# Second mixture of experts: tiles of 256 rows with one expert become two half tiles of 128 rows with an expert each

## The chip, the cores and the metric

The kernel runs on one core of one Trainium2 chip. The metric is the device time of one execution in microseconds. Times are device times; a profiled execution is one execution recorded by the hardware profiler, with a span from its first to its last instruction.

## What is computed

The reference is a two-layer network over x of 64 x 128 tokens with 128 channels: cross attention, a block with latent attention and a mixture of four experts, a second cross attention, and a second mixture of eight experts. The change touches only the last one:

```python
scores = xf @ router_w.T
top_v, top_i = jax.lax.top_k(scores, 2)
routing_w = jax.nn.softmax(top_v, axis=-1)
for e in range(8):
    w_e = jnp.sum(jnp.where(top_i == e, routing_w, 0.0), axis=-1)
    h = jax.nn.gelu(xf @ expert_w1[e].T, approximate=False)
    out = out + h @ expert_w2[e].T * w_e[:, None]
```

There are 8192 tokens, each goes to two experts, so 16384 rows are to be multiplied by 128 x 512 and 512 x 128 weights of an expert that is known only at run time.

## The kernel before

The stages run one after the other: two narrow attentions, the first mixture (`mixture`), the wide attention (`wide_attention`), the second mixture (`experts`). While the wide attention runs, `Routing` ranks its tokens and scatters each token's normalized row, its place and its routing weight to a buffer in DRAM, `e1_rows`, one region of rows per expert. The `Tables` class (`te1_` tiles) then works out, on DVE, how these regions are cut into tiles: `which` holds the expert of each tile and `start` its first row. A tile is 256 rows (`TS`) of one expert, in two parts of 128 (`SUB`). An expert's last tile is filled up with empty rows, so the program has room for the worst case, `tile_count(2, 8)` = (16384 + 8 x 255) // 256 = 71 tiles. The tables are made in two parts: `early` (called in the last group of the wide attention) makes the first 40 tiles, which are known to be full, and `count` (at the start of the stage) the rest.

In `experts` the tiles go through a ring of eight buffers (`RING`). The engines do this for a tile, each in its own instruction stream and with semaphores between them:

- SP (`load_tile`, L2721) loads 256 rows into `G`; it waits until the buffer's previous rows have been scattered (`returned`).
- PE (`turn_tile`, L2574) transposes the two parts into `pX`; ACT makes the high half `TH` in float16 (L2624) and DVE the rest `TL` (L2671).
- PE (`raise_`) multiplies the upper layer. The 512 hidden channels go in two halves of two blocks of 128; a product is three matmuls in float16 (`product`, L134 to L136: high by high, high by low, low by high). A matmul here has a block of the weights (in `YW`) as its stationary operand and 256 rows of the tile as columns, into `pU`.
- ACT applies the GELU twice (L2631 gives `gh`, L2634 `g32`); DVE makes `gl` (L2679).
- PE (`lower`) multiplies the lower layer: for each of two blocks and each of two parts of rows three matmuls of 128 columns, added up in `pL`.
- DVE multiplies by the routing weight (L2687) and POOL scatters the two parts to their tokens' places in `e1_back` (L2658).

The order on PE for tile k is: transposes of tile k+2, first upper half of k+1, first lower half of k, second upper half of k+1, second lower half of k. The order is written by hand in `tile`. The expert of a tile is in a register, so the column of each weight block in `YW` is worked out in registers right before the matmul that uses it; the program's order shows such an instruction as ISA, and plain additions as REGISTER_ALU.

`tiles` lays the loop out: tiles 0 to 7 written out, then three turns of a loop over eight tiles, then (SP fills empty rows, waits for all rows) three more turns, then the remaining tiles written out (56 to 70, the tail). `entries` loads, before each eight tiles, the next nine expert numbers on PE (L2557), or eight starts on SP, from `which` and `start` into registers.

After the last scatter SP loads the results of all tokens in 16 groups, DVE adds them to X (L2712) and ACT sends X out.

Of the kernel before, what the change touches and what calls it, by code (L numbers as in the profile page):

```python
# [6 lines left out]
F32 = mybir.dt.float32  # L7
# [953 lines left out]
TS, SUB = 256, 2  # L961
ROW = 132
# [8 lines left out]
def tile_count(choices, experts):  # L971

    return (choices * NB * P + experts * (TS - 1)) // TS

# [251 lines left out]
class Tables:  # L1226
# [4 lines left out]
    EARLY = 40  # L1231

    def __init__(self, nc, c, ctx):
        self.nc, self.c, self.E = nc, c, E1
        self.K, M = tile_count(2, E1), NB * P // TS
        assert self.EARLY <= ((NG - 4) * TG * 2 - E1 * (TS - 1)) // TS
# [10 lines left out]
        self.inclusive, self.number = sb("inclusive", [P, E1, E1], F32), sb("number", [P, tile_count(2, E1), 1], F32)  # L1247
        self.counts, self.more = sb("counts", [P, E], F32), sb("more", [P, E, M], F32)
# [6 lines left out]
        self.empty = sb("empty", [P, SUB, ROW], F32)  # L1255
        self.own, self.cleared, self.brought = sem("own"), sem("cleared"), sem("brought")
        self.counted, self.filled = sem("counted"), sem("filled")
        self.steps_taken = 0

    def bring(self, sp):  # L1260
        for tensor, name in ((self.base8, "base8"), (self.steps, "steps"), (self.inclusive, "inclusive"),
                             (self.number, "number")):
            sp.dma_start(tensor[:], self.c["ins"][name]).then_inc(self.brought, 16)
# [16 lines left out]
    def tiles_of(self, dve, counts):  # L1280
# [4 lines left out]
        self.then(dve, dve.tensor_reduce(out=self.taken[:], in_=self.more[:], op=ALU.add, axis=AX.X))  # L1285

    def up_to(self, dve):
        E = self.E
        self.then(dve, dve.tensor_tensor(self.below[:], self.over(self.taken[:], [P, E, E]), self.inclusive[:], ALU.mult))
        self.then(dve, dve.tensor_reduce(out=self.upto[:], in_=self.below[:], op=ALU.add, axis=AX.X))  # L1290
        self.then(dve, dve.tensor_scalar(self.jump[:], self.taken[:], -float(TS), float(CAP), ALU.mult, ALU.add))

    def entries(self, dve, first, count, spare):
        E = self.E
        past, hop = (spare[:, n * count * E:(n + 1) * count * E].rearrange("p (k e) -> p k e", e=E) for n in (0, 1))
# [6 lines left out]
        self.then(dve, dve.scalar_tensor_tensor(start, number.rearrange("p k o -> p (k o)"), float(TS), start, ALU.mult,  # L1302
                                                ALU.add))
        if first:
            self.then(dve, dve.tensor_scalar(start, start, self.offset[:, 0:1], None, ALU.add))
        dve.tensor_scalar(self.c["which"][:, first:first + count], which, float(E - 1), None, ALU.min)
        self.then(dve, dve.tensor_scalar(self.c["start"][:, first:first + count], start, float(E * CAP), None, ALU.min))

    def early(self, dve, part, spare):

        E, running = self.E, self.c["running"]
        if part == 0:
            dve.wait_ge(self.brought, 16 * 4)
            dve.wait_ge(self.cleared, 3)
            self.then(dve, dve.scalar_tensor_tensor(self.counts[:], running[:, 0, :], -float(TS - 1), self.base8[:, 0, :],
                                                    ALU.add, ALU.subtract))
            self.tiles_of(dve, self.counts)
            self.up_to(dve)
        elif part == 1:
# [5 lines left out]
            self.then(dve, dve.tensor_scalar(self.offset[:], self.done[:, 0:1], float(TS), None, ALU.mult))  # L1325
# [3 lines left out]
    def count(self, dve, spare):  # L1329
# [3 lines left out]
        self.tiles_of(dve, self.counts)  # L1333
        self.then(dve, dve.tensor_tensor(self.taken[:], self.taken[:], self.done[:, :E], ALU.subtract))
        self.up_to(dve)
        self.then(dve, dve.scalar_tensor_tensor(self.jump[:], self.further[:], float(TS), self.jump[:], ALU.mult, ALU.add))
# [3 lines left out]
    def fill(self, sp):  # L1340

        def blank(row):
            sp.dma_start(self.rows_dram[row, :].rearrange("(s p) c -> p s c", s=SUB), self.empty[:]).then_inc(self.filled, 16)
# [6 lines left out]
        blank(slice(self.E * CAP, self.E * CAP + TS))  # L1350
        for row in ends:
            blank(bass.ds(row, TS))
        sp.wait_ge(self.filled, 16 * (self.E + 1))


def wide_attention(nc, c, X, late, late_hi, late_lo, route, tables):
# [5 lines left out]
    with ExitStack() as ctx:  # L1362
# [306 lines left out]
        def _(dve):  # L1669
# [77 lines left out]
            def step(g, p, b, nxt, nxt2):  # L1747
# [29 lines left out]
                if g[0] is None and g[1] == NG - 1 and b < 3:  # L1777
                    tables.early(dve, b, Qh[:, 1 - p].rearrange("p k t -> p (k t)").bitcast(F32))
# [131 lines left out]
def mixture(nc, c, X, S, second, parts, out=None):  # L1910
# [12 lines left out]
    with ExitStack() as ctx:  # L1923
# [11 lines left out]
        inclusive, number = sb("inclusive", [P, E1, E1], F32), sb("number", [P, tile_count(2, E1), 1], F32)  # L1935
# [544 lines left out]
def experts(nc, c, X, parts, out, route, tables):  # L2480
# [3 lines left out]
    K = tile_count(NR, E)  # L2484
    M = NB * P // TS
    rows_dram, back = c[f"{tag}_rows"], c[f"{tag}_back"]
    with ExitStack() as ctx:
# [11 lines left out]
        gh, gl, g32 = sb("gh", [P, 4, 2, TS], F16), sb("gl", [P, 4, 2, TS], F16), sb("g32", [P, 2, 2, TS], F32)  # L2499
# [4 lines left out]
        pU = pb("pU", [P, 4, 2, TS])  # L2504
# [21 lines left out]
        split = Tables.EARLY // RING - 1  # L2526
# [27 lines left out]
        def entries(engine, tensor, k, count):  # L2554

            src = tensor[0:1, k[1]:k[1] + count] if k[0] is None else tensor[0:1, bass.ds(at(k), count)]
# [3 lines left out]
            return values  # L2560
# [7 lines left out]
        def _(pe):  # L2568
            def turn_tile(k):
                pe.wait_ge(loaded[k[1] % RING], turns(k, 16, 16))  # L2570
# [6 lines left out]
            def raise_(k, half, e):  # L2577
# [90 lines left out]
        def _(dve):  # L2668
# [34 lines left out]
            tables.count(dve, out_rows[:].rearrange("p r s d -> p (r s d)"))  # L2703
# [12 lines left out]
        def _(sp):  # L2716
            def load_tile(k, row, after, nxt, nxt2):
# [3 lines left out]
                sp.dma_start(G[:, r], rows_dram[bass.ds(row, TS), :].rearrange("(s p) c -> p s c", s=SUB)).then_inc(  # L2721
                    loaded[r], 16)
# [15 lines left out]
def build(nc, ins, out):  # L2738
# [3 lines left out]
    with ctx:  # L2742
        def sb(name, shape, dt):
# [18 lines left out]
            "which": sb("which", [P, tile_count(2, E1)], I32), "start": sb("start", [P, tile_count(2, E1)], I32), "small_all": small, "ins": ins,  # L2762
# [43 lines left out]
def shape_constants():  # L2806
# [23 lines left out]
    for what, (_, d) in (("q", q_rows(i)), ("k", k_rows(i))):  # L2830
# [19 lines left out]
            "steps": across(np.arange(NB * P // TS, dtype=f)[None, :] * TS),  # L2850
            "inclusive": across(np.tril(np.ones((E1, E1), f))),
            "number": across(np.arange(tile_count(2, E1), dtype=f)[:, None])}
# [50 lines left out]
```

## Time and profile before

| what | value |
|---|---|
| timed runs | 1818.80, 1819.71, 1823.86 us; median 1819.71 us |
| span of the profiled execution | 1818.3 us; the page lists no other time of that execution, and the median of the runs lies 1.4 us above it |
| PE matmuls | 1468.8 us busy (81%), 22193 instructions |
| PE weight loads | 1100.7 us (61%) |
| DVE | 1324.1 us (73%) |
| ACT | 1168.5 us (64%) |
| POOL | 790.0 us (43%) |
| L2658, scatter of finished rows on POOL | 142 instructions, 147.2 us |
| L2631 and L2634, the two GELUs on ACT | 142 each, 84.9 and 84.1 us |
| L2679, rest of the GELU on DVE | 142, 98.3 us |

How to read it: busy time is the time in which at least one instruction of an engine is under way. Matmuls are pipelined, so the durations of neighbours overlap; how fast they follow each other is read from their starts. Register and semaphore instructions are not counted as busy; the rows of a line show those of PE under PEldq, with the time that the record lasts. In the timeline and the chain a row begins with the start in us from the span's start and the duration in us; brackets tell how long the engine was idle and what released it.

### The profile page before, as it was taken

Reading aid. Unit: us, or ns where it says so; the run is one execution under the profiler, and the core shown is the slowest. Engines: PE = TensorE matmul, PEld = TensorE weight load, DVE = VectorE, ACT = ScalarE, POOL = GpSimd, SP = SyncE. Lnnn points to the kernel's source line nnn. Section 1 sums busy time; section 2 is a strip of 40 time slices with the busy share of each in tenths; the row PEclk is TensorE's granted clock in tenths of the full one; section 3 lists DMA queues with packets and bytes.
Section 4 is the critical chain, followed back from the end, with each engine's and each line's share of the span. In section 5 each row is a group of like instructions: output and inputs, shape, how many; then the busy total and the mean of one; then the engine's idle time right before and its main releaser. Section 6 shows DMA issues by size and latency. Waiting matters only on the chain. (4 is left out here: it accounts for less than half of the span.)

```text
span 1818.3 us, 61954 instructions
## 1 busy us (share of the span) xinstructions
PE 1468.8 (81%) x22193; PEld 1100.7 (61%) x22194; DVE 1324.1 (73%) x3697; ACT 1168.5 (64%) x2992; POOL 790.0 (43%) x836
## 2 busy tenths in 40 slices
PE   3999999937999999995217985999999986799990
PEld 2666666625666666664216872777767765677880
DVE  4887888748999999975544655788888885566665
ACT  2766666723565556555317984999999983577770
POOL 1000000022333333322873562448778777766660
PEclk9999999958999999997558996999999996899995
DMA  3222122000110011000112222001111112232228
GB/s 93 63 60 62 58 72 61 27 9 28 37 37 26 31 37 37 25 32 11 42 60 71 75 59 57 25 14 49 46 49 37 37 34 64 86 100 87 74 69 278
DMA packets 120153, 100.94 MB, mean 56 GB/s; under 512 B 18387, under 2 KB 111318, under 8 KB 119920
## 3 DMA queue, kind: packets, MB, share of 16 engines
q1 hardware_dynamic: 98000, 67.75, 12.9%
q0 software_dynamic: 12928, 25.60, 4.0%
q10 hardware_dynamic: 8992, 4.47, 0.8%
q8 instruction: 149, 2.44, 0.6%
q14 instruction: 84, 0.69, 0.1%
HBM read 43.44 MB, written 32.96 MB: 42 GB/s over the span
## 5 line engine op out<-in xcount | busy, mean ns | idle before, releaser
L2658 POOL DMA_INDIRECT e_back<-e_out_rows,e_G x142 | 147.2, 1037 | 77.2 <-issue 51.7
L1613 ACT ACTIVATE w_weights<-w_pS,w_ng 128x77 f32<-128x77 f32 x512 | 158.9, 359 | 21.7 <-DVE w_ng L1710 21.7
L581 ACT ACTIVATE m_PT<-m_pS 128x1024 f32<-128x1024 f32 x128 | 130.5, 1020 | 60.3 <-PE m_pS L451 58.5
L581 ACT ACTIVATE a_PT<-a_pS 77x1024 f32<-77x1024 f32 x128 | 130.6, 1020 | 48.1 <-PE a_pS L451 47.2
L732 DVE TENSOR_REDUCE m_mx<-m_pM 128x8 f32<-128x1024 f32 x128 | 155.6, 1216 | 6.3 <-PE m_pM L422 5.1
L1216 POOL DMA_INDIRECT e_rows<-re_R,re_index x128 | 130.0, 1016 | 55.3 <-issue 48.1
L2679 DVE TENSOR_TENSOR e_gl<-e_g,e_gh 128x512 f16<-128x512 f32 x142 | 98.3, 692 | 58.9 <-ACT e_g L2634 53.7
L854 POOL TENSOR_SCALAR a_var<-a_aggr 128x4 f32<-128x4 f32 x16 | 3.1, 194 | 290.3 <-DVE a_aggr L656 290.3
L1613 ACT ACTIVATION_READ_ACCUMULATOR w_weights<-w_pS,w_ng 128x1 f32 x512 | 122.1, 241 | 0.0
L2631 ACT ACTIVATE e_gh<-e_pU 128x512 f16<-128x512 f32 x142 | 84.9, 598 | 47.5 <-PE e_pU L136 47.5
L134 PE MATMUL e_pL<-YW,e_gh 128*128 x568 | 110.4, 222 | 1.7 <-DVE e_gl L2679 1.4
L1837 POOL TENSOR_TENSOR w_weights<-w_weights,w_rec 128x616 f32<-128x616 f32 x64 | 78.2, 1221 | 74.4 <-DVE w_rec L1715 74.0
L135 PE MATMUL e_pL<-YW,e_gh 128*128 x568 | 105.1, 223 | 0.1
L136 PE MATMUL e_pL<-YW,e_gl 128*128 x568 | 104.1, 221 | 0.0
L732 DVE TENSOR_REDUCE a_mx<-a_pM 128x8 f32<-128x616 f32 x128 | 101.1, 789 | 0.5 <-PE a_pM L422 0.5
L2262 POOL DMA_INDIRECT e_back<-e_out_rows,e_G x70 | 71.8, 1026 | 63.8 <-DVE e_out_rows L2413 49.5
L2401 DVE TENSOR_TENSOR e_gl<-e_g,e_gh 128x512 f16<-128x512 f32 x70 | 49.4, 706 | 48.4 <-ACT e_g L2197 46.0
L2634 ACT ACTIVATE e_g<-e_pU 128x512 f32<-128x512 f32 x142 | 84.1, 592 | 0.0
L134 PE MATMUL e_pU<-e_TH,YW 128*128 128x256 f16 x284 | 79.0, 278 | 1.5 <-DVE e_TL L2671 1.0
L136 PE MATMUL e_pU<-e_TH,YW 128*128 128x256 f16 x284 | 78.9, 278 | 0.0
L135 PE MATMUL e_pU<-e_TL,YW 128*128 128x256 f16 x284 | 78.9, 278 | 0.0
L2237 POOL DMA_INDIRECT e_rows<-e_R,e_index x64 | 63.1, 986 | 22.2 <-issue 17.7
(402 smaller groups left out, 5636.0 us busy)
## 6 DMA issues: line engine op xcount, KB each, us to landing
e_G<-e_rows SPq DMA_DIRECT2D x106, 132.0 KB, 2.3
e_B<-e_back SPq DMA_DIRECT2D x16, 512.0 KB, 6.9
X<-in_x SPq DMA_DIRECT2D x16, 256.0 KB, 3.3
Qs<-a_qh SPq DMA_DIRECT2D x64, 64.0 KB, 2.3
Qs<-m_qh SPq DMA_DIRECT2D x64, 64.0 KB, 2.1
Ks<-m_kh SPq DMA_DIRECT2D x32, 128.0 KB, 2.1
YW<-e_back SPq DMA_DIRECT2D x16, 256.0 KB, 3.1
w_stage<-in_late SPq DMA_DIRECT2D x16, 256.0 KB, 2.8
```

What stands on the lines that cost most here:

```text
L134: pe.matmul(out, lh, rh, start=first, stop=False, **kw)
L135: pe.matmul(out, lh, rl, start=False, stop=False, **kw)
L136: return pe.matmul(out, ll, rh, start=False, stop=last, **kw)
L581: act.activation(PT[:NK, b % 2, 8 * half:8 * half + 8, :], pS[:NK, :, :], ACT.Exp, scale=float(1.0 / np.sqrt(HD))).then_inc(exp_done, 1)
L732: dve.tensor_reduce(out=mx[:, 8 * half:8 * half + 8], in_=pM[:, :, :NK], op=ALU.max, axis=AX.X).then_inc(m_max, 1)
L1216: pool.indirect_dma_start(out=self.rows_dram, out_offset=bass.IndirectOffsetOnAxis(ap=self.index[:, q, b, r:r + 1], axis=0), in_=self.R[:, ...
L1613: ac = act.activation(weights[:, b % 2, n, :], pS[:, n // HB, n % HB, :KC], ACT.Exp, bias=ng[:, b % 2, n:n + 1], scale=-1.0, accum_out=sum ...
L1837: pool.tensor_tensor(weights[:, b % 2], weights[:, b % 2], rec[:, b % 2].rearrange("p (h o) -> p h o", o=1).to_broadcast([P, WH_, KC]), AL ...
L2631: act.activation(gh[:, u], pU[:, u], ACT.Gelu).then_inc(hi, 1)
L2634: act.activation(g32[:, half], pU[:, u], ACT.Gelu).then_inc(full, 1)
L2658: pool.indirect_dma_start(out=back, out_offset=bass.IndirectOffsetOnAxis(ap=G[:, r, s, D:D + 1].bitcast(I32), axis=0), in_=out_rows[:, r, ...
L2679: dve.tensor_tensor(gl[:, u], g32[:, half], gh[:, u], ALU.subtract).then_inc(lo, 1)
```

## The change

A tile stays 256 rows in the ring, but its two parts of 128 rows become half tiles (`HS` = 128) that may belong to different experts. The tables are made for half tiles: `which` and `start` have `half_count()` = 136 entries, ceil((16384 + 8 x 127) / 128) rounded up to an even number, and 80 of them are early. That gives 136 / 2 = 68 tiles. `raise_` and `lower` now go by rows instead of by hidden blocks: the half `half` is the half tile's 128 rows with all four blocks of its expert.

```diff
+def half_count():
+    return -(-(2 * NB * P + E1 * (HS - 1)) // HS // SUB) * SUB
...
-    EARLY = 40
+    EARLY = 80
...
-        E, M = self.E, NB * P // TS
-        self.then(dve, dve.tensor_tensor(self.more[:], counts[:].rearrange("p (e o) -> p e o", o=1).to_broadcast([P, E, M]),
+        E, M = self.E, NB * P // HS
+        more = spare[:, :E * M].rearrange("p (e m) -> p e m", e=E)
+        self.then(dve, dve.tensor_tensor(more, counts[:].rearrange("p (e o) -> p e o", o=1).to_broadcast([P, E, M]),
...
-    K = tile_count(NR, E)
-    M = NB * P // TS
+    K = half_count() // SUB
...
-            src = tensor[0:1, k[1]:k[1] + count] if k[0] is None else tensor[0:1, bass.ds(at(k), count)]
+            first, count = SUB * k[1], SUB * count
+            src = tensor[0:1, first:first + count] if k[0] is None else tensor[0:1, bass.ds(at(k, SUB), count)]
...
-            return values
+            return [values[n:n + SUB] for n in range(0, count, SUB)]
...
-                pe.wait_ge(loaded[k[1] % RING], turns(k, 16, 16))
+                pe.wait_ge(loaded[k[1] % RING], turns(k, 16 * SUB, 16 * SUB))
...
-                for f in range(2):
-                    mm = product(pe, pU[:, u, f, :], parts(0, e * FF + (2 * half + f) * P, P),
-                                 (TH[:, k[1] % 2, :], TL[:, k[1] % 2, :]), first=f == 0, last=f == 1, check=False)
+                rows = slice(half * HS, (half + 1) * HS)
+                for f in range(FC):
+                    mm = product(pe, pU[:, u, f, :], parts(0, e[half] * FF + f * P, P),
+                                 (TH[:, k[1] % 2, rows], TL[:, k[1] % 2, rows]), first=f == 0, last=f == FC - 1,
+                                 check=False)
...
-                for f in range(2):
-                    for s in range(SUB):
-                        ts, final = slice(s * P, (s + 1) * P), half == 1 and f == 1
-                        y = pL[:, k[1] % 2, s * D:(s + 1) * D]
-                        mm = product(pe, y, (gh[:, u, f, ts], gl[:, u, f, ts]), parts(1, e * FF + (2 * half + f) * D, D),
-                                     first=half == 0 and f == 0 and s == 0, last=final, check=False)
+                y = pL[:, k[1] % 2, half * D:(half + 1) * D]
+                for f in range(FC):
+                    mm = product(pe, y, (gh[:, u, f, :], gl[:, u, f, :]), parts(1, e[half] * FF + f * D, D),
+                                 first=half == 0 and f == 0, last=f == FC - 1, check=False)
...
-                sp.dma_start(G[:, r], rows_dram[bass.ds(row, TS), :].rearrange("(s p) c -> p s c", s=SUB)).then_inc(
-                    loaded[r], 16)
+                for s in range(SUB):
+                    sp.dma_start(G[:, r, s, :], rows_dram[bass.ds(row[s], HS), :]).then_inc(loaded[r], 16)
```

The order of PE's instructions, in the second loop of `tiles`, from the addition that follows the transposes: the first upper half of a tile before the change (`e_pU` is the upper layer's bank, `e_TH` and `e_TL` the tile's two float16 parts, `YW` the weights).

```order
L134 ISA
L134 MATMUL e_pU<-e_TH,YW 128x256
L135 MATMUL e_pU<-e_TL,YW 128x256
L136 ISA
L136 MATMUL e_pU<-e_TH,YW 128x256
L134 ISA
L134 MATMUL e_pU<-e_TH,YW 128x256
L135 MATMUL e_pU<-e_TL,YW 128x256
L136 ISA
L136 MATMUL e_pU<-e_TH,YW 128x256
```

The first half of the same upper half after it:

```order
L134 ISA
L134 MATMUL e_pU<-e_TH,YW 128x128
L135 MATMUL e_pU<-e_TL,YW 128x128
L136 ISA
L136 MATMUL e_pU<-e_TH,YW 128x128
L134 ISA
L134 MATMUL e_pU<-e_TH,YW 128x128
L135 MATMUL e_pU<-e_TL,YW 128x128
L136 ISA
L136 MATMUL e_pU<-e_TH,YW 128x128
```

The pattern of two register instructions per three matmuls stays, the matmuls have half the columns, and the pattern comes four times per half in place of two.

The first lower half of a tile in the same loop, before the change (`e_gh` and `e_gl` are the two float16 parts of the GELU, `e_pL` the lower layer's bank): six matmuls, one block of the weights.

```order
L134 ISA
L134 MATMUL e_pL<-YW,e_gh 128x128
L135 ISA
L135 MATMUL e_pL<-YW,e_gh 128x128
L136 MATMUL e_pL<-YW,e_gl 128x128
L134 MATMUL e_pL<-YW,e_gh 128x128
L135 MATMUL e_pL<-YW,e_gh 128x128
L136 MATMUL e_pL<-YW,e_gl 128x128
```

The same six matmuls after it, two blocks of the weights:

```order
L134 ISA
L134 MATMUL e_pL<-YW,e_gh 128x128
L135 ISA
L135 MATMUL e_pL<-YW,e_gh 128x128
L136 MATMUL e_pL<-YW,e_gl 128x128
L134 ISA
L134 MATMUL e_pL<-YW,e_gh 128x128
L135 ISA
L135 MATMUL e_pL<-YW,e_gh 128x128
L136 MATMUL e_pL<-YW,e_gl 128x128
```

A block of the weights was used for two parts of rows in turn; now it is used once, and each use has its own two register instructions.

## Rows read from the trace of the kernel before

**Rows 1.** The page's 40 slices: busy tenths of PE, granted clock.

```profile
PE   3999999937999999995217985999999986799990
PEclk9999999958999999997558996999999996899995
```

**Rows 2.** Busy time by stretch: stretch, length, PE, PEld, DVE, ACT, POOL, granted clock, DMA.

```profile
1120.00:1140.00 20.00, 14.86 (x181) 10.17 (x179) 12.39 (x32) 17.92 (x80) 7.38 (x8) 1.00 0.10 28
...
1556.00:1567.00 11.00, 6.38 (x44) 5.49 (x45) 1.57 (x4) 2.63 (x6) 8.56 (x9) 0.53 0.30 92
...
1596.00:1729.00 133.00, 126.30 (x1517) 105.37 (x1518) 85.69 (x160) 98.80 (x201) 82.75 (x80) 1.00 0.30 87
```

**Rows 3.** The chain of work that ended last, in the loops of the stage.

```profile
1569.93 0.41 PE e_pX L2574 x2
...
1595.95 1.28 issue
...
1607.12 0.23 PE e_pX L2574 x2
...
1610.19 0.23 PE e_pX L2574 x2
...
1622.57 1.21 issue
```

**Rows 4.** The timeline of PE in the tail: transposes of two tiles, two apart.

```profile
1757.69 0.39 PE L2574 MATMUL e_pX<-ident,e_G 128*128 128x128 f32 x2
...
1763.51 0.39 PE L2574 MATMUL e_pX<-ident,e_G 128*128 128x128 f32 x2
```

**Rows 5.** The timeline of PE at the start of a lower half.

```profile
1651.60 0.23 PE L134 MATMUL e_pL<-YW,e_gh 128*128 x1
1651.72 0.23 PE L135 MATMUL e_pL<-YW,e_gh 128*128 x1
1651.79 0.22 PE L136 MATMUL e_pL<-YW,e_gl 128*128 x1
1651.84 0.22 PE L134 MATMUL e_pL<-YW,e_gh 128*128 x1
1651.90 0.22 PE L135 MATMUL e_pL<-YW,e_gh 128*128 x1
```

**Rows 6.** Lines L134, L135, L136 from 1596 to 1649: PE's register instructions, ns.

```profile
L134 PEldq FUSED_REGOPS  x128: 46/46/60, 1597.6 to 1648.3; - x128
...
L135 PEldq FUSED_REGOPS  x64: 46/46/46, 1598.6 to 1648.4; - x64
...
L136 PEldq FUSED_REGOPS  x64: 46/46/46, 1597.7 to 1647.8; - x64
```

**Rows 7.** Line L2557 over the run: loads into registers, ns minimum, median, maximum.

```profile
L2557 PEldq TENSOR_LOAD <-which x10: 308/852/1150, 1528.2 to 1753.3; - x10
```

**Rows 8.** The timeline of PE in the head of the stage.

```profile
1534.95 0.29 PE L134 MATMUL e_pL<-YW,e_gh 128*128 x1 [0.64 <-DVE e_gl L2679]
...
1560.62 0.66 PE L2574 MATMUL e_pX<-ident,e_G 128*128 128x128 f32 x2 [8.66 <-DMA e_G<-e_rows]
...
1566.19 0.59 PE L2574 MATMUL e_pX<-ident,e_G 128*128 128x128 f32 x2
```

**Rows 9.** Line L1301: one of the tables' operations, its early part and its rest.

```profile
L1301 DVE TENSOR_REDUCE te_start<-w_Qh x1: 486/486/486, 1490.8 to 1490.8; 128x40 f32<-128x320 f32 x1
L1301 DVE TENSOR_REDUCE te_start<-e_out_rows x1: 411/411/411, 1527.8 to 1527.8; 128x31 f32<-128x248 f32 x1
```

**Rows 10.** The timeline at the end of the stage: last scaling and scatters.

```profile
1775.08 0.42 DVE L2687 TENSOR_TENSOR e_out_rows<-e_pL,e_G 128x256 f32<-128x256 f32 x1 [1.38 <-PE e_pL L136]
1776.36 0.98 POOL L2658 DMA_INDIRECT e_back<-e_out_rows,e_G  x1 [0.34 <-issue]
1777.65 0.98 POOL L2658 DMA_INDIRECT e_back<-e_out_rows,e_G  x1 [0.30 <-issue]
```

**Rows 11.** The page's DMA issues: transfer, count, KB each, median us to landing.

```profile
e_G<-e_rows SPq DMA_DIRECT2D x106, 132.0 KB, 2.3
```

More of the change, by code:

```diff
@@ L1246, in __init__ @@
         self.base8, self.steps = sb("base8", [P, 1, E1], F32), sb("steps", [P, 1, M], F32)
-        self.inclusive, self.number = sb("inclusive", [P, E1, E1], F32), sb("number", [P, tile_count(2, E1), 1], F32)
-        self.counts, self.more = sb("counts", [P, E], F32), sb("more", [P, E, M], F32)
+        self.inclusive, self.number = sb("inclusive", [P, E1, E1], F32), sb("number", [P, half_count(), 1], F32)
+        self.counts = sb("counts", [P, E], F32)
         self.taken, self.upto, self.jump = sb("taken", [P, E], F32), sb("upto", [P, E], F32), sb("jump", [P, E], F32)
@@ L1260, in bring @@
     def bring(self, sp):
-        for tensor, name in ((self.base8, "base8"), (self.steps, "steps"), (self.inclusive, "inclusive"),
+        for tensor, name in ((self.base8, "base8"), (self.steps, "half_steps"), (self.inclusive, "inclusive"),
                              (self.number, "number")):
@@ L1278, in over, with tiles_of @@
         return v.rearrange("p (o e) -> p o e", o=1).to_broadcast(shape)
-    def tiles_of(self, dve, counts):
-        E, M = self.E, NB * P // TS
-        self.then(dve, dve.tensor_tensor(self.more[:], counts[:].rearrange("p (e o) -> p e o", o=1).to_broadcast([P, E, M]),
+    def tiles_of(self, dve, counts, spare):
+        E, M = self.E, NB * P // HS
+        more = spare[:, :E * M].rearrange("p (e m) -> p e m", e=E)
+        self.then(dve, dve.tensor_tensor(more, counts[:].rearrange("p (e o) -> p e o", o=1).to_broadcast([P, E, M]),
                                          self.steps[:].to_broadcast([P, E, M]), ALU.is_gt))
-        self.then(dve, dve.tensor_reduce(out=self.taken[:], in_=self.more[:], op=ALU.add, axis=AX.X))
+        self.then(dve, dve.tensor_reduce(out=self.taken[:], in_=more, op=ALU.add, axis=AX.X))
     def up_to(self, dve):
@@ L1290, in up_to @@
         self.then(dve, dve.tensor_reduce(out=self.upto[:], in_=self.below[:], op=ALU.add, axis=AX.X))
-        self.then(dve, dve.tensor_scalar(self.jump[:], self.taken[:], -float(TS), float(CAP), ALU.mult, ALU.add))
+        self.then(dve, dve.tensor_scalar(self.jump[:], self.taken[:], -float(HS), float(CAP), ALU.mult, ALU.add))
     def entries(self, dve, first, count, spare):
         E = self.E
-        past, hop = (spare[:, n * count * E:(n + 1) * count * E].rearrange("p (k e) -> p k e", e=E) for n in (0, 1))
+        past, hop = (part[:, :count * E].rearrange("p (k e) -> p k e", e=E) for part in spare)
         which, start, number = self.which[:, :count], self.start[:, :count], self.number[:, :count, :]
@@ L1301, in entries @@
         self.then(dve, dve.tensor_reduce(out=start, in_=hop, op=ALU.add, axis=AX.X))
-        self.then(dve, dve.scalar_tensor_tensor(start, number.rearrange("p k o -> p (k o)"), float(TS), start, ALU.mult,
+        self.then(dve, dve.scalar_tensor_tensor(start, number.rearrange("p k o -> p (k o)"), float(HS), start, ALU.mult,
                                                 ALU.add))
@@ L1314, in early @@
             dve.wait_ge(self.cleared, 3)
[L1315 removed]
+            self.then(dve, dve.scalar_tensor_tensor(self.counts[:], running[:, 0, :], -float(HS - 1), self.base8[:, 0, :],
                                                     ALU.add, ALU.subtract))
[L1317 removed]
+            self.tiles_of(dve, self.counts, spare[0])
             self.up_to(dve)
@@ L1324, in early @@
             self.then(dve, dve.tensor_tensor(self.further[:], self.done[:, 1:], self.done[:, :E], ALU.subtract))
-            self.then(dve, dve.tensor_scalar(self.offset[:], self.done[:, 0:1], float(TS), None, ALU.mult))
+            self.then(dve, dve.tensor_scalar(self.offset[:], self.done[:, 0:1], float(HS), None, ALU.mult))
         else:
@@ L1342, in blank @@
         def blank(row):
-            sp.dma_start(self.rows_dram[row, :].rearrange("(s p) c -> p s c", s=SUB), self.empty[:]).then_inc(self.filled, 16)
+            sp.dma_start(self.rows_dram[row, :], self.empty[:, 0, :]).then_inc(self.filled, 16)
         sp.wait_ge(self.cleared, 3)
@@ L1777, in step @@
                 if g[0] is None and g[1] == NG - 1 and b < 3:
-                    tables.early(dve, b, Qh[:, 1 - p].rearrange("p k t -> p (k t)").bitcast(F32))
+                    tables.early(dve, b, [half[:, 1 - p].rearrange("p k t -> p (k t)").bitcast(F32) for half in (Qh, Ql)])
                 invert(g, b)
@@ L2701, in tile @@
                     split_tile(later(k, 2))
-            tables.count(dve, out_rows[:].rearrange("p r s d -> p (r s d)"))
+            tables.count(dve, [out_rows[:, 4 * n:4 * n + 4].rearrange("p r s d -> p (r s d)") for n in (0, 1)])
             split_tile((None, 0))
@@ L2761, in build @@
             "running": sb("running", [P, 1, E1], F32),
-            "which": sb("which", [P, tile_count(2, E1)], I32), "start": sb("start", [P, tile_count(2, E1)], I32), "small_all": small, "ins": ins,
+            "which": sb("which", [P, half_count()], I32), "start": sb("start", [P, half_count()], I32), "small_all": small, "ins": ins,
         }
```

26 lines of the change are left out of this document (14 added, 12 removed).

## Prediction

> **What bounds the kernel now.** I read the page's forty slices first, then the busy time by stretch, then the chain of waits, and went from there into the timeline and the rows of single lines. The slices [rows 1] show TensorE at 9 tenths for most of the run; the change touches only the last part, the second experts, from about 1524 us on, and the making of their tables. By stretch [rows 2] the loop of that part (1596 to 1729) has PE busy for 126.30 of 133 us, while DVE has 85.69, ACT 98.80 and POOL 82.75. So PE's side sets the pace there, but "busy" counts overlapping matmuls, so it doesn't say whether the array or the engine's instruction stream is the limit.
>
> The chain [rows 3] tells the pace: two transposes (L2574) begin each tile, 3.07 us after those of the tile before (1607.12 to 1610.19), and eight tiles take 26.62 us from one "issue" to the next (1595.95 to 1622.57). The issue of 1.2 to 1.3 us is the loading of the expert numbers into registers. In the tail, which is written out without a loop, the same matmuls take 2.91 us per tile (two tiles from 1757.69 to 1763.51) [rows 4]. The matmuls are the same; the loop only has three more register additions per tile. That it is 0.16 us slower per tile says that **the sequencer of PE, not the array, sets the loop's pace**: register work is no longer hidden there.
>
> What is the register work? The column of each weight in YW is an expert number times 512 plus an offset, worked out by a fused register instruction ahead of the matmul that uses it. In two turns of the loop (16 tiles) there are 128, 64 and 64 of them [rows 6], that is 16 per tile. Their price is read where PE's queue has run empty, at the start of a lower half [rows 5]: the first product begins at 1651.60, the second, with one address between them, at 1651.72; the next ones, with none between, come 0.05 to 0.07 us apart. So one address takes 0.12 to 0.13 us of the sequencer; I take 0.124. 16 of them are 2.0 us of the 3.07 us of a loop tile; the remaining 1.1 us are semaphore waits, additions and the matmuls' own issue.
>
> **The change part by part.** *Fewer tiles.* 68 in place of 71. The loops keep 6 turns of 8; the three that go are of the tail: 3 x 2.91 = -8.7 us.
>
> *The products.* A tile has the same columns: 12 products of 256 columns of the upper layer become 24 of 128. In the lower layer products of 128 columns already follow each other by 0.056 us (1651.84 to 1651.90, 1651.79 to 1651.84) [rows 5], so 24 would take 1.34 us of the array and the 12 took 12 x 0.109 = 1.31: nothing to speak of, and covered by what follows. If that cover goes, it is 0.03 us a tile, 2 us in all.
>
> *The addresses.* Each half now has its own expert, so each of its four upper and four lower blocks needs its own two addresses (high and low part): 8 per product step, four steps, 32 per tile in place of 16. The order shows them one by one ahead of the matmuls. 16 x 0.124 = 2.0 us per tile. Since the loop's sequencer has no slack, a loop tile goes from 3.07 to 5.07 us: 48 x 2.0 = +96. The loop's 26.62 us hold 8 x 3.07 + 1.28 and some 0.8 us in which a full queue held the sequencer; with the array waiting instead, most of that goes: 6 x -0.7 = -4. In the tail the array hides up to about 0.15 us per tile, so a tile goes from 2.91 to 4.75: 12 x 1.85 = +22, less 2 because the last tile has no upper steps left: +20.
>
> The price's bounds: the record of such an instruction lasts 0.046 us [rows 6]; 0.13 is the widest gap. With 0.046 a tile costs 0.74 more, with 0.13 it costs 2.1. I take 0.124, since the gap is a start-to-start time and holds fetch and hand-over. The Trainium skill, Perfetto Trace Analysis, section on the sequencer-only instruction, says the same of records: only the execution is reported, and what precedes and follows it is hidden. By the record alone the sum would be 1858 (a rival below); the 0.12 us gap speaks for the larger price.
>
> *Register loads.* PE now loads 18 expert numbers per turn in place of 9. Loads took 0.308 us (one value) to 0.852 (nine) [rows 7], so about 0.068 per value, 0.6 per turn: 6 x 0.6 = +3.6 in the loops and 0.6 in the tail; it lies on the sequencer, so in full.
>
> *The head, tiles 0 to 7.* Now PE starts its first lower half at 1534.95 and stands for 8.66 us before 1560.62, since the ring of eight tile buffers is full until POOL's first scatters give the first one back and it is loaded again [rows 8]. The loop's first transposes come at 1569.93 [rows 3]. Afterwards: 7.7 tiles (tile 0's turn and first upper half are done by then) of 4.75 = 36.6 us, plus 1.9 for the load, from 1534.95 + 1.4 (tables, next): 1574.8. That is +4.9: the wait for the ring is swallowed, because PE reaches the ninth buffer only at about 1562.
>
> *Tables.* At the start of the stage DVE makes them before PE can begin. 320 against 248 elements took 0.486 and 0.411 us, 0.00104 per element [rows 9]. Counting tiles goes from 256 to 512 elements twice (+0.53), the entries from 248 to 448 four times (+0.83): +1.4, counted in the head. The early part in the wide attention grows by 2 x 0.27 + 4 x 0.33 = 1.9, beside ACT and PE; bounds 0 and 1.9, I take +1.
>
> *SP.* Two loads of a half each in place of one of 132 KB, which landed 2.3 us after issue [rows 11], eight tiles ahead: hidden as long as SP issues both within 5 us; without the cover it would be the 2.3 us once. *POOL.* Two scatters per tile, 1.29 apart [rows 10], need 2.6 us of a tile; at 3.07 they trailed at the end, so the last pair began 0.8 us after its rows were ready (1775.50 to 1776.36). At 5 us per tile POOL waits for PE: -0.7. ACT and DVE do per tile what they did, and idle more.
>
> *Sum.* Loops 96 - 4 + 3.6 = 95.6; tail 20 + 0.6 - 8.7 = 11.9; head 4.9; wide attention 1; POOL -0.7. Together +112.7 us on the profiled span of 1818.3: 1931. The median of the three runs shown (1819.71) lies 1.4 above that span, so **1932 us**, 6% slower.
>
> **The rivals.** *Record price, 0.046 us per address.* Loop tiles 3.81: 48 x 0.74 + 3.6 = 39; tail 12 x 0.55 - 8.7 = -2; the head's 8.66 us of waiting swallow the rest; 1: +38, 1858 with the 1.4. For it: the record's length. Against it: the gap of 0.12, and that the loop is slower than the tail at all.
>
> *The addresses stay hidden (the other side).* If the sequencer runs ahead of the array, they cost nothing and the array's 2.91 to 3.07 us stay: -8.7 + 1 = 1811 in the span, 1812 by the median; with the larger register loads charged 1817. It decides if an address costs under about 0.01 us beyond what the array covers. For it: later addresses in a half leave no gap (1651.84 onward) [rows 5]. Against it: only because the queue has been filled; over a tile 32 x 0.124 = 4.0 us of addresses can't lie under 2.9 us of array. The Trainium skill, TensorE: Matmul & The Clock Gate, section on architectural detail, tells of a queue 64 deep on TensorE: that is how far ahead a sequencer can be, and by it alone the time would be this 1812; the loop against the tail [rows 3, 4] speaks against it, since a queue evens out but can't make up a deficit that lasts.
>
> *The clock falls.* With the array working 2.9 of 5 us the granted clock could go to 1.2 GHz. Then a tile is bound by the array: one such tile took 5.57 us (1560.62 to 1566.19) [rows 8], in a stretch at 0.53 [rows 2]. 48 x 0.5 + 20 x 0.8 = +40: 1972. Against it: 181 matmuls in 20 us (1120 to 1140) kept a clock of 1.00 [rows 2], 9 per us, and 50 in 5.07 us are 9.9.
>
> *Not what it says.* That three tiles go is fixed in the program, so this is no case of its own.
>
> **How the numbers follow.** Forecast 0.82, record price 0.06, hidden 0.05, clock 0.07. The forecast's own range is 1905 to 1950 (price 0.115 to 0.13, stalls kept or gone, head 0 to 10). To leave out no more than 2 in 10 the range goes up to the clock's case: 1900 to 1972. A measurement of this kernel tells 0.3%, 5.5 us, from no change. Hidden is the only case that is not slower: 0.03 faster, 0.02 the same (1817); slower 0.95.
>
> **What would show it.** Right: the loop's transposes 5.0 to 5.1 us apart, tail 4.7 to 4.8, eight loop tiles 42 to 43 us, PE's idle gaps before weight loads put down to issue, 32 register instructions per tile, matmul count over the stage nearly unchanged in columns, no 8.66 us wait before the ninth buffer's transposes, POOL waiting for DVE. Wrong: transposes at 3.1 us (hidden), 3.8 (record price), or 5.6 with a granted clock near 0.5.

## The result and the profile after

The changed kernel takes 1947.82 us (median of 4 runs, 1947.12 to 1949.68), the kernel before 1821.78 us in the same comparison (median of 4, 1818.80 to 1824.48): ratio 1.0698, 95% interval 1.0679 to 1.0718. The prediction was 1932 us, slower, with a range of 1900 to 1972. The profiled execution took 1947.12 us, its span is 1945.3 us.

First the page's slices after, PE and granted clock, then the busy time of the six loop turns (stretch, length, PE, PEld, DVE, ACT, POOL, granted clock, DMA):

```profile
PE   3999999659999999942399589999997598988890
PEclk9999999769999999955599799999998699999895
```

```profile
1580.70:1843.80 263.10, 236.24 (x2400) 175.99 (x2401) 99.52 (x192) 122.59 (x240) 95.07 (x97) 0.95 0.19 51
```

PE still looks nearly full: 9 tenths in the slices, 90% in the loops. Against [rows 2] that hides the point. DVE, ACT and POOL fell from 62 to 74% of the stretch to 36 to 47%, because their work per tile stayed while the tile grew. The pace is in the timeline of PE, here the transposes that begin a tile: those for the ninth buffer, the loops' first, three within a turn of the loop, the first ones of four later turns (the last of them starts the tail) and two of the tail:

```profile
1568.67 0.41 PE L2581 MATMUL e_pX<-ident,e_G 128*128 128x128 f32 x2
...
1580.66 0.41 PE L2581 MATMUL e_pX<-ident,e_G 128*128 128x128 f32 x2 [1.92 <-issue]
...
1679.53 0.41 PE L2581 MATMUL e_pX<-ident,e_G 128*128 128x128 f32 x2
...
1684.63 0.41 PE L2581 MATMUL e_pX<-ident,e_G 128*128 128x128 f32 x2
...
1689.74 0.41 PE L2581 MATMUL e_pX<-ident,e_G 128*128 128x128 f32 x2
...
1712.58 0.41 PE L2581 MATMUL e_pX<-ident,e_G 128*128 128x128 f32 x2 [2.15 <-issue]
...
1757.17 0.41 PE L2581 MATMUL e_pX<-ident,e_G 128*128 128x128 f32 x2 [2.18 <-issue]
...
1800.74 0.66 PE L2581 MATMUL e_pX<-ident,e_G 128*128 128x128 f32 x2 [2.17 <-issue]
...
1843.81 0.47 PE L2581 MATMUL e_pX<-ident,e_G 128*128 128x128 f32 x2 [1.73 <-issue]
...
1848.78 0.41 PE L2581 MATMUL e_pX<-ident,e_G 128*128 128x128 f32 x2
1853.72 0.41 PE L2581 MATMUL e_pX<-ident,e_G 128*128 128x128 f32 x2
```

A loop tile takes 5.10 us (1679.53 to 1684.63) where it took 3.07 [rows 3], a tail tile 4.94 (1848.78 to 1853.72) where it took 2.91 [rows 4]. The tile that needs the ninth buffer starts its transposes at 1568.67 with no wait; the 8.66 us of [rows 8] are gone.

PE's register instructions in two loop turns (1667.1 to 1754), from the rows of L134, L135 and L136, and the loads of expert numbers over the whole run, from L2564; durations are minimum, median, maximum in ns:

```profile
L134 PEldq FUSED_REGOPS  x254: 46/46/60, 1669.5 to 1753.9; - x127
...
L135 PEldq FUSED_REGOPS  x125: 46/46/46, 1671.0 to 1753.8; - x125
...
L136 PEldq FUSED_REGOPS  x128: 46/46/51, 1669.6 to 1753.3; - x128
...
L2564 PEldq TENSOR_LOAD <-which x10: 545/1594/1615, 1533.5 to 1883.2; - x10
```

507 records in 16 tiles (a few are missing, or lie past the end of the window): 32 per tile, twice those of [rows 6]. At a lower half the products now come in the rhythm of the addresses throughout, not only at its start as in [rows 5]:

```profile
1706.81 0.23 PE L134 MATMUL e_pL<-YW,e_gh 128*128 x1
1706.93 0.23 PE L135 MATMUL e_pL<-YW,e_gh 128*128 x1
1707.00 0.22 PE L136 MATMUL e_pL<-YW,e_gl 128*128 x1
1707.09 0.23 PE L134 MATMUL e_pL<-YW,e_gh 128*128 x1
1707.21 0.23 PE L135 MATMUL e_pL<-YW,e_gh 128*128 x1
```

Each row marked L134 or L135 has an address ahead of it and starts 0.09 to 0.12 us after the row before; L136, without one, 0.07. And the other engines wait for PE, POOL by way of DVE (waits from 1600 to 1880: total us, times, longest):

```profile
POOL e_back L2665 <- DVE e_out_rows L2694: 155.1, 50, 5.7
ACT e_gh L2638 <- PE e_pU L136: 105.5, 100, 1.9
DVE e_out_rows L2694 <- PE e_pL L136: 95.1, 52, 2.1
...
PEld e_pL L134 <- issue: 26.3, 99, 0.4
...
PEld e_pU L134 <- issue: 17.9, 90, 0.4
```

PE's weight loads wait for "issue", its own instruction stream. Where the 127.0 us of span went, by the starts of these rows:

| stretch | before | after | difference | predicted |
|---|---|---|---|---|
| up to w_Kl (last projection of the wide attention) | 1474.24 | 1471.94 | -2.3 | 0 |
| w_Kl to the stage's first transposes | 53.07 | 60.59 | +7.5 | +2.4 |
| to the loops' first transposes | 42.62 | 48.13 | +5.5 | +3.5 |
| the loops | 160.19 | 263.15 | +103.0 | +95.6 |
| tail, to the last scatter | 47.53 | 60.52 | +13.0 | +11.2 |
| last scatter to the end | 40.69 | 40.98 | +0.3 | 0 |

The first row is no effect of the change: over the nine other profiles w_Kl lies between 1470 and 1476 us in kernels of both kinds.

### The profile page after: what moved, and what is told of

The parts are those of the page before. It is cut to its first block and busy times, and to the rows that moved or that the text cites. A ratio compares the mean times of both kernels' runs of the same rounds, so it can differ in the third digit from the quotient of the medians.

```text
span 1945.3 us, 64515 instructions
## 1 busy us (share of the span) xinstructions
PE 1580.2 (81%) x22895; PEld 1161.4 (60%) x22896; DVE 1319.0 (68%) x3685; ACT 1165.2 (60%) x2977; POOL 778.1 (40%) x830
## 5 line engine op out<-in xcount | busy, mean ns | idle before, releaser
L2665 POOL DMA_INDIRECT e_back<-e_out_rows,e_G x136 | 136.9, 1007 | 211.0 <-DVE e_out_rows L2694 184.2
L2686 DVE TENSOR_TENSOR e_gl<-e_g,e_gh 128x512 f16<-128x512 f32 x136 | 94.1, 692 | 91.1 <-PE e_pL L136 66.8
L134 PE MATMUL e_pL<-YW,e_gh 128*128 x544 | 126.7, 233 | 15.4 <-issue 3.6
L134 PE MATMUL e_pU<-e_TH,YW 128*128 128x128 f16 x544 | 127.9, 236 | 2.3 <-DVE e_TL L2678 1.1
L136 PE MATMUL e_pU<-e_TH,YW 128*128 128x128 f16 x544 | 127.9, 236 | 0.0
L135 PE MATMUL e_pL<-YW,e_gh 128*128 x544 | 126.6, 233 | 0.1
L135 PE MATMUL e_pU<-e_TL,YW 128*128 128x128 f16 x544 | 124.0, 229 | 0.0
L136 PE MATMUL e_pL<-YW,e_gl 128*128 x544 | 122.5, 226 | 0.0
L2694 DVE TENSOR_TENSOR e_out_rows<-e_pL,e_G 128x256 f32<-128x256 f32 x68 | 28.9, 425 | 122.8 <-PE e_pL L136 122.8
L2269 POOL DMA_INDIRECT e_back<-e_out_rows,e_G x70 | 71.6, 1022 | 63.9 <-DVE e_out_rows L2420 49.6
L2408 DVE TENSOR_TENSOR e_gl<-e_g,e_gh 128x512 f16<-128x512 f32 x70 | 49.4, 705 | 47.9 <-ACT e_g L2204 44.3
```

The costliest lines, as they stand in the source:

```text
L134: pe.matmul(out, lh, rh, start=first, stop=False, **kw)
L135: pe.matmul(out, lh, rl, start=False, stop=False, **kw)
L136: return pe.matmul(out, ll, rh, start=False, stop=last, **kw)
L2665: pool.indirect_dma_start(out=back, out_offset=bass.IndirectOffsetOnAxis(ap=G[:, r, s, D:D + 1].bitcast(I32), axis=0), in_=out_rows[:, r, ...
L2686: dve.tensor_tensor(gl[:, u], g32[:, half], gh[:, u], ALU.subtract).then_inc(lo, 1)
```

## The experiments

The theory: PE's instruction stream paces the stage, at 0.124 us per weight address. The rivals: products of 128 columns are slow in themselves; or something else of the half tiles (layout, loads, larger register loads) is. The first four kernels tell these apart.

**Both halves with one expert.** In the changed kernel:

```diff
-    parts(0, e[half] * FF + f * P, P)
+    parts(0, e[0] * FF + f * P, P)
-    parts(1, e[half] * FF + f * D, D)
+    parts(1, e[0] * FF + f * D, D)
```

> The changed kernel, but both halves of a tile take the first half's expert, so the second half's products reuse the addresses of the first: 16 per tile instead of 32, with all 68 tiles, half tables, 18 expert numbers per load and products of 128 columns kept. Left out: the second half's own expert. If PE's sequencer sets the pace through the weight addresses, the loop's tiles go back from 5.10 us to 3.1 to 3.2 us apart and the time to about 1830 us (48 x 1.95 + 12 x 1.9 less than 1948). If instead the narrow products or the half-tile layout cost the time, tiles stay near 5 us and the time at about 1945.

Measured 1833.42 us, ratio to before 1.0085 (1.0068 to 1.0102). Two transposes of neighbouring tiles, and the register instructions of two turns on L134:

```profile
1667.91 0.39 PE L2581 MATMUL e_pX<-ident,e_G 128*128 128x128 f32 x2
1671.05 0.39 PE L2581 MATMUL e_pX<-ident,e_G 128*128 128x128 f32 x2
```

```profile
L134 PEldq FUSED_REGOPS  x128: 46/46/60, 1634.8 to 1689.1; - x128
```

With 128 of them instead of 254 the tile is at 3.14 us again. Half tables, 48 products of 128 columns and register loads of 18 numbers are all still there, so neither layout nor narrow products make the 5.10. The loops are not quite those of the kernel before: they take 172.89 us (1576.29 to 1749.18) against 160.19. The longer register loads are some 4.4 of these 12.7 us, and after three of the turns the granted clock fell (last section); the rest is not taken apart.

**32 addresses without half tiles.** The kernel before, with the products in pieces of 128 columns, the expert numbers loaded twice and the second 128 rows on the second set of registers:

```diff
+                if bring is c["which"]:
+                    values = list(zip(values, entries(engine, bring, (i, first), more)))
...
-                    mm = product(pe, pU[:, u, f, :], parts(0, e * FF + (2 * half + f) * P, P),
...
+                    for s in range(SUB):
+                        ts = slice(s * P, (s + 1) * P)
+                        mm = product(pe, pU[:, u, f, ts], parts(0, e[s] * FF + (2 * half + f) * P, P),
...
-                        mm = product(pe, y, (gh[:, u, f, ts], gl[:, u, f, ts]), parts(1, e * FF + (2 * half + f) * D, D),
+                        mm = product(pe, y, (gh[:, u, f, ts], gl[:, u, f, ts]), parts(1, e[s] * FF + (2 * half + f) * D, D),
```

> The kernel before with 32 weight addresses per tile and nothing else of the change: the expert numbers are loaded twice (two loads of nine per turn) into two sets of registers, the products are 128 columns wide, and the second 128 rows use the second set. The same expert, the same 71 tiles. If the addresses are the cause, loop tiles go from 3.07 to 5.0 to 5.1 us and the time to 1945 to 1965 us (after's 1948 and three tail tiles of 4.9 more, less what the tables cost). If the half tiles with experts of their own (tables, layout, other loads) are the cause, it stays at 1822 to 1830.

**Narrow products alone.** The same with `e` in place of `e[s]` and one set of registers, so 16 addresses:

> The kernel before with each upper product in two pieces of 128 columns, the addresses still 16 per tile. If the sequencer's addresses are the cause, 12 more matmuls per tile cost little: 0 to 0.15 us a tile, 1820 to 1832 us. If narrow products are what costs, tiles of 4 to 5 us and over 1880 us.

The first took 1958.10 us, ratio 1.0766 (1.0748 to 1.0784), the second 1820.95, ratio 1.0008 (0.9998 to 1.0018). The timeline of the first, start and end of its loops and two tiles within, then the same ends of the second:

```profile
1575.30 0.41 PE L2576 MATMUL e_pX<-ident,e_G 128*128 128x128 f32 x2 [2.06 <-issue]
...
1630.66 0.41 PE L2576 MATMUL e_pX<-ident,e_G 128*128 128x128 f32 x2
1635.76 0.41 PE L2576 MATMUL e_pX<-ident,e_G 128*128 128x128 f32 x2
...
1838.56 0.41 PE L2576 MATMUL e_pX<-ident,e_G 128*128 128x128 f32 x2 [1.88 <-issue]
```

```profile
1569.70 0.41 PE L2574 MATMUL e_pX<-ident,e_G 128*128 128x128 f32 x2 [0.82 <-issue]
...
1732.47 0.41 PE L2574 MATMUL e_pX<-ident,e_G 128*128 128x128 f32 x2 [0.78 <-issue]
```

The loops take 263.26 us with 32 addresses, 162.77 with 16. That is the price measured by itself: 100.5 us, less 6 second register loads of 0.91 each, over 48 x 16 = 768 addresses, 0.124 us each. The products themselves cost next to nothing here: 576 more of them make the loops 2.6 us longer (160.19 to 162.77), 0.005 us each at most. And 263.26 is the changed kernel's 263.15: with the addresses, and none of the half tiles, its loops come out the same. That they agree to 0.1 us is partly chance, since this kernel loads twice nine numbers per turn and the changed one once 18.

**No addresses.** The expert numbers on PE as constants, in the changed kernel and in the one before:

```diff
             def tile(k, e, en, nxt, nxt2):
+                e, en = (k[1] % E, (k[1] + 1) % E), ((k[1] + 1) % E, (k[1] + 2) % E)
...
-            e0, = entries(pe, c["which"], (None, 0), 1)
+            e0 = (0, 1)
-            tiles(pe, tile, c["which"], final=lambda: pe.wait_ge(tables.counted, 1))
+            tiles(pe, tile, final=lambda: pe.wait_ge(tables.counted, 1))
```

> The changed kernel, with the expert numbers on PE as constants: no weight addresses and no register loads on PE. Left out: the true choice of expert (the second layer's results are of wrong experts). If PE's instruction stream sets the pace, the tiles come down to the array's 2.9 us and the time to 1800 to 1815 us; it also says what the change would be worth with addresses for nothing. If the array, the vector engines or the transfers set the pace at 5 us, it stays near 1945.

> The kernel before with the expert numbers on PE as constants: no weight addresses, no register loads on PE. Left out: the true choice of expert. If PE's instruction stream sets the loop's pace in the kernel before too (tiles 3.07 against 2.91 us, and 1.2 us per turn for the loads), it falls to 1800 to 1810 us (48 x 0.16 + 6 x 1.2 = 15 less). If the array sets it, it stays within 0.3% of 1820. Its distance to the changed kernel with constants (1800) is what half tiles are worth with addresses for nothing: three tiles of 2.9 less the larger tables.

Measured 1800.14 us, ratio 0.9905 (0.9888 to 0.9922), and 1803.12, ratio 0.9910 (0.9894 to 0.9927). Tiles of the first, then of the second, in their loops:

```profile
1649.79 0.39 PE L2581 MATMUL e_pX<-ident,e_G 128*128 128x128 f32 x2
1652.69 0.39 PE L2581 MATMUL e_pX<-ident,e_G 128*128 128x128 f32 x2
```

```profile
1649.92 0.39 PE L2574 MATMUL e_pX<-ident,e_G 128*128 128x128 f32 x2
1652.80 0.39 PE L2574 MATMUL e_pX<-ident,e_G 128*128 128x128 f32 x2
```

Without addresses both kinds of tile stand at 2.90 and 2.88 us: that is the array. So in the kernel before, too, the instruction stream, register loads included, cost 17 us. And three tiles fewer are worth little even then: the two ratios can't be told apart. Three tiles of 2.9 us are 8.7; what takes them back is measured below.

**The loops written out**, in either kernel:

```diff
-            with engine.Fori(1, split, 1) as i:
-                some(i, 0, RING)
-            final()
-            with engine.Fori(split, whole - 1, 1) as i:
-                some(i, 0, RING)
-            for first in range((whole - 1) * RING, K, RING):
+            for first in range(RING, K, RING):
+                if first == split * RING:
+                    final()
```

> The kernel before with the loops of the second experts written out, so that PE has no additions of registers and no branches there; the 16 addresses and the loads of expert numbers stay. If the instruction stream sets the loop's pace by 0.16 us a tile, loop tiles come down from 3.07 to 2.9 us: 48 x 0.16 = 8 us less, about 1812. If the array or the other engines set it, or if bringing in the longer program costs as much, 1817 to 1825.

> The changed kernel with its loops written out. The 32 addresses stay, the additions go: loop tiles from 5.10 to the tail's 4.93 us, 48 x 0.17 = 8 us less, about 1940, still 6% over the kernel before. If the loops themselves were what costs (branches, boundaries), tiles go below 4.5 us and the time below 1920.

Measured 1806.71 us, ratio 0.9922 (0.9908 to 0.9936): **faster than both kernels**, by 0.8% against the one before; and 1932.85, ratio 1.0613 (1.0596 to 1.0630). Both gained more than expected, 13 and 15 us instead of 8. Two turns of the kernel before written out, with a tile within:

```profile
1644.29 0.41 PE L2571 MATMUL e_pX<-ident,e_G 128*128 128x128 f32 x2 [0.52 <-issue]
...
1668.45 0.41 PE L2571 MATMUL e_pX<-ident,e_G 128*128 128x128 f32 x2 [0.52 <-issue]
1671.57 0.39 PE L2571 MATMUL e_pX<-ident,e_G 128*128 128x128 f32 x2
...
1692.61 0.41 PE L2571 MATMUL e_pX<-ident,e_G 128*128 128x128 f32 x2 [0.53 <-issue]
```

A turn is 24.16 us instead of 26.62 [rows 3]. The tile's 0.17 us less are 1.4 of that. The other 1.1 lay at the turn itself: in the loop PE stands 1.21 us ahead of the turn's first transposes [rows 3], written out 0.52; and the tile after them takes 3.52 us in the loop (1623.79 to 1627.31), written out 3.12. The changed kernel written out shows the same (1708.30 to 1749.45, 41.15 us a turn, in place of 43.5):

```profile
1708.30 0.66 PE L2578 MATMUL e_pX<-ident,e_G 128*128 128x128 f32 x2 [1.49 <-issue]
...
1749.45 0.41 PE L2578 MATMUL e_pX<-ident,e_G 128*128 128x128 f32 x2 [1.50 <-issue]
```

**Why the stage starts late.** From w_Kl to the first transposes the kernels with the old tables take 53.1 to 54.8 us (five profiles), those with the half tables 60.4 to 60.6 (four). One kernel doubles the early entries before the change, the other makes fewer of them early after it:

```diff
-            self.entries(dve, 0, self.EARLY, spare)
+            for _ in range(2):
+                self.entries(dve, 0, self.EARLY, spare)
```

```diff
-    EARLY = 80
+    EARLY = 48
```

> The kernel before, with the table entries of the early part (2.94 us of VectorE at 1489.00 to 1491.94) computed twice in the same place. Two theories of why the stage starts 3.8 us late after the change. If VectorE is on the path at the end of the wide attention, the time from the last projection read (w_Kl) to the stage's first transposes grows from 53.1 us by 2.9 us or more (up to 6 where an instruction meets one of POOL's), as the changed kernel's grows to 60.6; time 1822 to 1826. If VectorE has slack there, as the prediction had it (1 us), it stays within 1 us of 53.1 and the late start comes from something else of the change.

> The changed kernel with 48 instead of 80 half tiles in the early part of the tables, so that its entries are 384 elements instead of 640 and those at the stage's start 704 instead of 448. If the early entries on VectorE delay the end of the wide attention, the time from w_Kl to the first transposes falls from 60.6 us by 2 to 5 us, less about 1 us for the larger late part; the whole time 1943 to 1947. If the early part has no such price, it only grows by the late part's 1 us: 61.6, and 1949.

Measured 1827.18 us, ratio 1.0030 (1.0020 to 1.0040), and 1941.91, ratio 1.0665 (1.0647 to 1.0683). The two ends of the stretch, in the timelines of DVE and PE, for the entries made twice and for 48 early ones:

```profile
1473.23 0.48 DVE L1703 TENSOR_TENSOR w_Kl<-w_pP,w_Kh 128x308 f16<-128x308 f32 x1
...
1532.39 0.66 PE L2575 MATMUL e_pX<-ident,e_G 128*128 128x128 f32 x2 [5.77 <-DMA e_G<-e_rows]
```

```profile
1472.38 0.48 DVE L1709 TENSOR_TENSOR w_Kl<-w_pP,w_Kh 128x308 f16<-128x308 f32 x1
...
1528.62 1.40 PE L2581 MATMUL e_pX<-ident,e_G 128*128 128x128 f32 x4 [7.26 <-DMA e_G<-e_rows]
```

59.16 and 56.24 us: 6.1 more than before from 2.9 us of extra DVE work, and 4.4 less than after though the late part had grown. So DVE is on the path there. Where most of the price arises is seen in the changed kernel's timelines, DVE and then POOL:

```profile
1486.84 1.17 DVE L1304 TENSOR_TENSOR w_Qh<-te_number,te_upto 128x640 f32<-128x640 f32 x1
...
1490.90 1.79 DVE L1313 TENSOR_SCALAR which<-te_which 128x80 int32<-128x80 f32 x1
...
1492.83 0.20 DVE L1722 RECIPROCAL w_rec<-w_sums 128x8 f32<-128x8 f32 x1
...
1498.53 2.66 DVE L1114 SCALAR_TENSOR_TENSOR re_R<-X,re_aggr,re_rstd 128x128 f32<-128x128 f32 x4
```

```profile
1491.45 1.16 POOL L1839 TENSOR_TENSOR YW<-w_stage,YW 128x512 f16<-128x512 f32 x1
...
1499.54 1.23 POOL L1844 TENSOR_TENSOR w_weights<-w_weights,w_rec 128x616 f32<-128x616 f32 x1
```

The entries hold DVE for 5.99 us (1486.84 to 1492.83) instead of 2.94, and the reciprocal that the attention waits for comes that much later. `which` takes 1.79 us instead of 0.29 before and ends 0.08 us after POOL's operation (1492.69 to 1492.61); the group `re_R`, shifted into POOL's next one, takes 2.66 instead of 1.13. The entries' 3.05 us and the group's 1.53 are 4.6 of the 6.1; the rest arises further on, where DVE waits for PE (for `X`, 2.33 instead of 1.53 us), and is not traced here. In the kernel with 48 early entries neither row lies beside an operation of POOL's like these two, and they take 0.19 and 1.13 us; with the entries made twice the group lies beside one again and takes 2.84.

The Trainium skill, SBUF — State Buffer, section on SBUF's two separate sides, says that GpSimd and VectorE, the latter in a two-port mode or with two inputs in SBUF, share a pair of ports which the operation that starts first holds for its whole length while the other is blocked. The ends of these rows agree; which of the two began first can't be read from them, since spans on POOL are rough. And the kernel with 48 entries moved and shortened DVE's operations, but not POOL's. So the ports as the reason are argued.

The second kernel's loops also got 2.8 us shorter (260.40 against 263.15). With 48 early entries the first loop has a single turn; its turn takes 41.79 us, and the others 43.1 to 44.9 as in the changed kernel. In that single turn the three register additions per tile are missing, as in a written-out loop, and its tiles take 4.8 to 5.1 us (1577.50 to 1582.49 is one of 4.99).

## Why the prediction was right, and where it missed

- *PE's instruction stream sets the pace, 0.124 us per address*: right, and measured by itself at 0.124. Loop tiles were forecast at 5.07 and came at 5.10. The Trainium skill, Perfetto Trace Analysis, section on the sequencer-only instruction, has a record show only the execution; the runs agree, 0.046 us of record for 0.124 us of the stream. The rival by the record (1858) and that of hidden addresses (1812) are out: the tile would have had to be 3.8 or 3.1 us. (With the register loads charged, the hidden case comes to 1816 by its own terms, 1812 + 3.6 + 0.6, not 1817.) The gap of 0.12 us that the price was read from also holds the issue of one product; only the 768 addresses with the same products on both sides show that this is small. The queue of the Trainium skill, TensorE: Matmul & The Clock Gate, section on architectural detail, which by itself would have given the 1812, doesn't help here: 5.10 us against the array's 2.90 is a deficit in every tile.
- *The stalls in the loops end, -4*: wrong. They were put down to a full queue. The two written-out kernels show that they belong to the turn of the loop, and they stayed: a turn of the changed kernel takes 43.5 us where the sum had 42.5 (26.62 + 16 - 0.7 + 0.6), and the first turn of each loop 44.6 to 44.8 (1712.58 to 1757.17 is one). The stalls kept are 4 of the 7.4 us by which the loops' term was too small, the tile's 0.03 us 1.4 and the register loads (next point) 0.8; most of the rest is in the first turns, which grew more than the others.
- *Register loads, +0.6 per turn*: 1.59 us for 18 numbers, 0.74 more than for nine [rows 7], so 0.14 a turn was missing.
- *Tail tile 4.75*: 4.94. The sum let the array hide 0.15 us of each tile. All 2.0 us were added instead. The written-out kernel before has tiles of 2.88 to 3.12 us with the array at 2.88, so its stream had no time to spare; that this is the reason in the tail too is argued, not tried alone.
- *The products, 0.03 us a tile without the cover*: right; without addresses 2.90 us with 24 narrow products and 2.88 with 12 wide ones in the upper layer.
- *SP, hidden*: right; no matmul from the loops' start to the last tile waits for a load.
- *The head swallows the wait for the ninth buffer*: right; no stop there. The stretch grew by 5.5 us instead of 3.5, since its tiles take 4.93 us, as in the tail.
- *Tables in the wide attention, +1, at most 1.9, beside ACT and PE*: wrong, and the largest miss in proportion. Measured: 7.5 us for all tables where 2.4 were taken; 1.4 of it is the late part as forecast, so the early part cost 6.1. The step that failed is the overlap: DVE has no slack at the end of that stage, and the shift brings its instructions beside POOL's, where two of them take 1.5 us longer each.
- *POOL, -0.7*: did not come. POOL does wait for DVE now, but the last pair of scatters starts 0.85 us after the rows are ready (the scaling ends at 1902.19, POOL starts at 1903.05), as it did before [rows 10]: that is the way from one engine to the other, not POOL trailing. The pair before shows it: POOL had stood idle for 2.15 us, and it too starts 0.86 us after its rows are ready (1899.52 to 1900.38).
- *The clock falls (1972)*: not as a case. It fell for a few us after each turn and was at 1.00 in the rest of it, and no time lost by it is seen (last section). The row held against it, 9 products per us at 1.00, says nothing of the standstills at the turns, after which it did fall.
- *Fewer tiles, -8.7*: with addresses for nothing they would be worth 8.7 us and the tables take 7.5 of them.

The span grew by 127.0 us, 14.3 more than the sum. Of these 7.4 are the loops, 5.1 DVE's early entries, 2.0 the head, 1.8 the tail with its scatter and 0.3 the end; the profiled run was 2.3 us early at w_Kl, which takes as much off.

## What to carry to other kernels

Count the instructions of the stream, register instructions included, against the array's time for the same work: in this program a weight that is chosen at run time costs one address, 0.124 us, each time it is used anew, so work that halves what an address serves doubles that bill, whatever it saves in padding. Two versions of a loop, or a loop and its written-out tail, with the same matmuls and another pace are a sign that the stream is the limit, and writing the loop out can then be a gain by itself (here 13 us of 1820). And before work is called hidden beside other engines, look at its own engine at that very place: here the end of a stage had less slack than its mean.

## What the runs showed of the hardware

- PE's granted clock fell to 0.50 (of 2.4 GHz, so its level of 1.2) after each turn's register load of 18 numbers, during which PE stood for 1.7 to 2.3 us (2.15 in the row at 1712.58). Three stretches around one turn of the changed kernel, by windows, with the columns of the loops' row above:

```profile
1700.00:1710.00 10.00, 9.44 (x99) 6.88 (x97) 4.10 (x8) 4.74 (x10) 3.93 (x4) 1.00 0.20 53
1714.30:1717.70 3.40, 3.27 (x31) 3.23 (x32) 0.69 (x1) 1.45 (x3) 0.00 (x0) 0.50 0.18 45
1717.70:1727.00 9.30, 8.64 (x96) 6.44 (x93) 4.10 (x8) 4.74 (x10) 4.26 (x4) 1.00 0.17 43
```

  The kernel before, which stands 1.2 us there, stays at 1.00 in the loops [rows 2, 3]. The length of the standstill does not decide it alone: with the halves on one expert the clock fell after 1.14 us (1576.29) and not after 1.50 (1606.30). In the 0.50 stretch the products follow each other every 0.11 us, so the array is then about as slow as the stream, and no loss is seen. The changed kernel written out shows it best: its tile after the turn takes 4.94 us with a fall (from 1708.30) and 5.06 without (from 1749.45). The 5.4 us of this tile in the loops, in place of 5.1, need not come from the clock; the kernel before takes 3.52 there in place of 3.07, at 1.00. With 16 addresses and narrow products a fall does cost: with the halves on one expert the tile after the turn takes 5.6 to 5.8 us where the clock fell and 4.2 where it did not.
- The first turn of each loop is slower than the next by 1.0 to 1.3 us with 32 addresses (44.59 against 43.57 in the changed kernel's second loop) and by 0.7 to 0.8 in the kernel before (27.30 against 26.56 in its first). Written out, the same first eight tiles take no longer than the next eight (24.18 and 24.21 us before the change, 41.28 and 41.18 after), so it belongs to the loop. Why is not shown.
- An instruction of DVE of 0.29 us takes 1.78 or 1.79 where it lies beside one of POOL's, in every one of the four kernels with the half tables and 80 early entries; with 48 entries, apart from it, 0.19.
